# Sixteen-head attention stages: order of the norm sums, a wait of PE, and the place of the low half

## The chip, the cores and the metric

One Trainium2 chip, one core. The metric is the device time of the kernel in microseconds. PE is TensorE, DVE is VectorE, ACT is ScalarE, POOL is GpSimd and SP is SyncE.

## What is computed

The reference runs four blocks, one after the other, over x of 64 sequences x 64 tokens x 256 features (4096 tokens), in float32:

- L0: a layer norm modulated by a condition, attention with 16 heads of 64, then a second norm and a GELU feed-forward.
- L1: an RMS norm, attention with 16 heads of 16, with q and k normalized and turned by a rotary embedding of the positions, then a second RMS norm and a SwiGLU feed-forward.
- L2: a layer norm, attention with 16 heads of 16 with biases and a rotary embedding, then a second norm and a GELU feed-forward, then a gated unit.
- L3: per sequence, two low-rank products with GELU between them.

The part around the change, for L1 and L2:

```python
h = norm(x) * (1 + scale) + shift          # per sequence; L1 takes no mean off, L2 does
q, k, v = split(h @ W_qkv)                  # 16 heads of 16
q, k = rope(q), rope(k)                     # L1 normalizes q and k first
attn = softmax(q @ k.T / 4)                 # 64 x 64 per sequence and head
x = x + gate * ((attn @ v) @ W_out + b_out)
```

## The kernel before, in words

The features lie on partitions and the tokens along the free axis. All 4096 tokens of x stay in SBUF as X. The work runs as eight stages: attention of L0, its feed-forward, attention of L1 (stage 1 here), its feed-forward, attention of L2 (stage 2 here), its feed-forward, the gated unit, and L3. Stages 1 and 2 are one function, `attention12`, called with l = 1 and l = 2. Each runs 8 chunks of 512 tokens, and a chunk is 4 steps of 128 tokens (a tile, two sequences). `step(c, t, p, more, ...)` is written out once for each engine; tt = 4c + t counts the tiles. The order on an engine is the order of the code, and the engines meet only at counting semaphores. In `steps`, a body of chunk c is its steps 1, 2 and 3 and then step 0 of the next chunk, which is called with tail=True. The very first step 0 stands alone (first=True).

Fp32 products that need full accuracy are made of three fp32r products, from a high half (HH, the value rounded by ACT's copy) and a low half (HL, what is left, subtracted by DVE).

A step of PE: the projection of q and k of tile tt + 2 (L1326; for the first tile of a chunk it waits for HL of that chunk, L1321), the scores of tile tt (L1531), in step 1 the mean (`pe_mean`, L337) and in step 3 the variance (`pe_var`, L349: the norm sums over features of a later chunk, as products with a constant matrix), each behind a wait for out_taken (L1537, L1540); then the transposes of the softmax weights of tile tt - 1 (`weights_t`, L1480, in two banks of four), the transposes of q and k of tile tt + 1 (L1467), of the attention's output of tile tt - 2 (L1506), the products for v of tile tt + 2 (L1336), the weighted sum of v for tile tt - 1 (L1494), and the output projection of tile tt - 2 (L1515). The output projection writes the PSUM bank that the norm sums use too. out_taken counts the residual's halves: DVE's `residual` (L1655) takes the projected tile out of that bank. `pe_mean` does something only where the norm takes a mean off (`centred`): in stage 2, not in stage 1.

A step of DVE: the residual of tile tt - 3, in stage 1 the sum of squares of tile tt + 2 (L1379), the maximum of the scores (L1671), the normalization of q and k of tile tt + 2 (in stage 1 three small operations L1385, L1387, L1389 and then L1396; in stage 2 only L1398), scores minus maximum (L1677), in step 1 of stage 2 x minus mean (L360), in step 3 the variance (L365), the lower part of k spread for the next scores (L1645), v of tile tt + 2, the reciprocal and the scaling of the output (L1690, L1693); at the end of step 3 the root's refinement and the norm (L370 to L382), and at the end of step 0 (the tail) the low half HL of the next chunk, that is, the chunk whose first tile PE projects in step 2 (`dve_hl`, L384). L1385's chain also waits for ACT's root of the sums (L1353, L1355).

A step of ACT: in stage 1 the square of q and k (L1348) and the root, the copies of the transposed weights (PTa, L1600), of q and k, and of the output (L1583 to L1587, L1578), the exponential of the scores (L1609), v, and one piece of the norm of a later chunk: in step 1 the square (L276), in step 2 a rounding (L281), in step 3 the logarithm and exponential of the root (L288, L290), in step 0 the high half HH (`act_hh`, L292).

A step of POOL: the rotary embedding of tile tt + 2 (L1405 in stage 1, L1419, L1421, L1424), in step 0 the addition of a whole chunk's residual to X (L1721, from chunk 2 on), in step 1 the sum of squares (L310), in step 2 its low part FB (L314), in step 3 the modulation of the norm (L321, L328), which makes H32, the value that HH and HL split.

`early` (L399) names the chunk whose norm is under way, two chunks ahead, and `late` (L407) the next chunk; at the end of a stage both go over to the feed-forward behind it. Chunk 0 of a stage comes ready from the stage before. For chunk 1, `act_hh` and `dve_hl` are called once by themselves, between the first step 0 and step 1 (L1631, L1706).

Of the kernel before, what the change touches and what calls it, by code (L numbers as in the profile page):

```python
# [20 lines left out]
TL = CH // P  # L21
# [30 lines left out]
def cond_stack_kernel(nc, io):  # L52
    ctx = ExitStack()
    with ctx:
# [1227 lines left out]
        def attention12(st, nxt, l):  # L1282
            if True:
# [165 lines left out]
                with nc.Block() as block:  # L1449
# [7 lines left out]
                    def _(pe):  # L1457
# [60 lines left out]
                        def step(c, t, p, more, tail=False, first=False):  # L1518
                            tt = c * TL + t
                            if ahead(t, more, tail, 2):  # L1520
                                pe_proj(pe, tt + 2, (t + 2) % TL, c + (t + 2) // TL, (p + (t + 2) // TL) % 2, False)
                            if more or not tail:
                                pe.wait_ge(q_sb.h, q_sb.at(tt + 1))
                                pe.wait_ge(ka_sb.h, ka_sb.at(tt + 1)); pe.wait_ge(kd_sb.h, kd_sb.at(tt + 1))
                                pe.wait_ge(s_sub.h, s_sub.at(tt))
                                pe.sem_inc(s_go.h, 1)
                                for g in range(2):
                                    for b in range(2):
                                        for z in range(2):
                                            rows = slice(z * 64, (z + 1) * 64)  # L1530
                                            last = nc.tensor.matmul(SB_[b * T:(b + 1) * T, z, g * 4 * T:(g + 1) * 4 * T],  # L1531
                                                                    QT[t % 2][rows, g, b * T:(b + 1) * T],
                                                                    KB[t % 2][rows, g, b].rearrange("p h k -> p (h k)"), start=True, stop=True)
                                last.then_inc(s_ready.h, 1)
                            f, cc = early(fr, nf, c, more)
                            if t == 1:
                                pe.wait_ge(out_taken.h, out_taken.at(2 * (tt - 2)))  # L1537
                                f.pe_mean(pe, cc)
                            if t == 3:
                                pe.wait_ge(out_taken.h, out_taken.at(2 * (tt - 2)))  # L1540
                                f.pe_var(pe, cc)
                            prev = (t - 1) % TL
                            if not first:
                                weights_t(pe, tt - 1, prev, more or not tail)
                            if ahead(t, more, tail, 1):
                                qk_t(pe, tt + 1, (t + 1) % TL)
                            if past(tt, 2):
                                out_t(pe, tt - 2)
                            if ahead(t, more, tail, 2):
                                pe_v(pe, tt + 2, (t + 2) % TL, c + (t + 2) // TL, (p + (t + 2) // TL) % 2, False)  # L1550
                            if not first:
                                weigh(pe, tt - 1, prev)
                            if past(tt, 2):
                                if t == 1 and f.centred:
                                    pe.wait_ge(f_d.h, f.at(f_d, cc + 1))
                                if t == 3:
                                    pe.wait_ge(f_v.h, f.at(f_v, cc + 1))
                                project(tt - 2, t)
# [11 lines left out]
                    def _(act):  # L1570
# [18 lines left out]
                        def step(c, t, p, more, tail=False, first=False):  # L1589
                            tt = c * TL + t  # L1590
                            prev = (t - 1) % TL
                            if ahead(t, more, tail, 2):
                                act_square(act, tt + 2)
                                if t != 0:
                                    act_root(act, tt + 2)
                            if not first:
                                for i, bank in enumerate((TR_PA, TR_PB)):
                                    act.wait_ge(pt_ps.h, pt_ps.at(2 * tt - 1 + i))
                                    act.wait_ge(o_ps.h, o_ps.at(tt - 1))
                                    nc.scalar.activation(PT[:, 4 * i:4 * i + 4].rearrange("p r q -> p (r q)"), bank[:], ACT.Copy).then_inc(pt_sb.h, 1)  # L1600
                            if ahead(t, more, tail, 2) and t == 0:
                                act_root(act, tt + 2)
                            if ahead(t, more, tail, 1):
                                q_t(tt + 1, (t + 1) % TL)
                            if past(tt, 2):
                                oh(tt - 2, t)
                            if more or not tail:
                                act.wait_ge(s_sub.h, s_sub.at(tt + 1))
                                nc.scalar.activation(SP[t % 2][:], SP[t % 2][:], ACT.Exp, scale=DH1 ** -0.5).then_inc(p_exp.h, 1)  # L1609
                            if ahead(t, more, tail, 2):  # L1610
                                act_v(act, tt + 2, (t + 2) % TL)
                            f, cc = early(fr, nf, c - 1 if tail else c, more)
                            if t == 1:
                                f.act_square(act, cc)
                            if t == 2:
                                f.act_sqh(act, cc)
                            if t == 3 and more:
                                f.act_rstd(act, cc)
                            if tail and more:
                                f.act_hh(act, cc, 1 - p)  # L1620
                            if more < 2 and not first:
                                wt.high(act, 2)
# [5 lines left out]
                        q_t(0, 0)  # L1628
                        fr.act_rstd(act, 1)
                        step(0, 0, 0, 2, first=True)  # L1630
                        fr.act_hh(act, 1, 1)  # L1631
                        steps(act, step)
                        oh(NT - 1, 1)

# [1 line left out]
                    def _(dve):  # L1636
# [24 lines left out]
                        def step(c, t, p, more, tail=False, first=False):  # L1661
                            tt = c * TL + t
# [19 lines left out]
                                f.dve_v(dve, cc)  # L1682
                            if ahead(t, more, tail, 1):
                                spread_k(tt + 1, (t + 1) % TL)
                            if ahead(t, more, tail, 2):
                                dve_v(dve, tt + 2, (t + 2) % TL)
                            if not first:
# [5 lines left out]
                                nc.vector.tensor_tensor(OT[:], ov[:, :, 0:DH1], rs[:].unsqueeze(2).to_broadcast([P, H, DH1]), ALU.mult).then_inc(o_sb.h, 1)  # L1693
                            if t == 3 and more:
                                f.dve_norm(dve, cc)
                            if tail and more:
                                f.dve_hl(dve, cc, 1 - p)

                        for t in range(2):
                            dve_sum(dve, t)  # L1700
# [2 lines left out]
                        spread_k(0, 0)  # L1703
                        step(0, 0, 0, 2, first=True)
                        fr.dve_norm(dve, 1)
                        fr.dve_hl(dve, 1, 1)  # L1706
                        steps(dve, step)
                        for tt in (NT - 2, NT - 1):
                            residual(tt, tt % TL, NCH - 1, 1)
# [419 lines left out]
```

## Time and profile before

| | us |
|---|---|
| median of 3 runs | 2206.26 (2197.68 to 2216.82) |
| the profiled execution, its own time | 2202.69 |
| its span, first to last instruction | 2200.9 |
| PE busy | 1962.6 (89%) |
| DVE busy | 1387.8 (63%) |
| ACT busy | 1016.6 (46%) |
| POOL busy | 825.0 (37%) |
| mean granted clock of TensorE | 0.963 of full speed |

The durations below come from the profiled execution. A busy share is a mean over eight stages with different limits, so the stages have to be read one by one. Idle time of an engine is given in brackets with what ended it.

### The profile page before, as it was taken

What the parts mean: (1) busy time and instruction counts of PE and PEld (TensorE: products, weight loads), DVE (VectorE), ACT (ScalarE), POOL (GpSimd) and SP (SyncE); (2) the same over time, 40 slices, a digit from 0 to 9 for tenths busy, and PEclk for the clock granted to TensorE, in tenths of its full rate; (3) what the DMA queues carried; (4) which work ended last, traced back from release to release, by engine and by line L of the source; (5) the groups of instructions that cost most, each with busy time, mean ns of one, the idle gap of its engine ahead of it and who ended that gap; (6) DMA issues with size and microseconds to landing.
All of it is one profiled execution on the core that took longest, in us unless ns stands there. A gap on an engine that the chain in (4) does not pass through costs nothing. (4 is left out here: it accounts for less than half of the span.)

```text
span 2200.9 us, 40916 instructions
## 1 busy us (share of the span) xinstructions
PE 1962.6 (89%) x15270; PEld 1524.0 (69%) x15270; DVE 1387.8 (63%) x2122; ACT 1016.6 (46%) x1725; POOL 825.0 (37%) x737
## 2 busy tenths in 40 slices
PE   5999999999997998588887799988999889998897
PEld 3788787888875776466666677766776667776674
DVE  3565665666564555488888567758888745553554
ACT  2444343444445665355655433324554556652322
POOL 2211211111013344567767433446677824340000
PEclk7999999999998999799998999999999999999998
DMA  5100000000010000100000000010000000003222
GB/s 176 68 1 2 2 1 2 1 1 1 1 39 25 0 0 1 43 1 2 0 1 1 26 0 0 0 39 2 2 0 1 2 29 0 0 1 104 87 68 77
DMA packets 25860, 44.57 MB, mean 20 GB/s; under 512 B 3952, under 2 KB 11952, under 8 KB 25584
## 3 DMA queue, kind: packets, MB, share of 16 engines
q1 hardware_dynamic: 25712, 42.48, 5.8%
q8 instruction: 107, 1.75, 0.3%
q14 instruction: 41, 0.34, 0.0%
HBM read 36.18 MB, written 6.29 MB: 19 GB/s over the span
## 5 line engine op out<-in xcount | busy, mean ns | idle before, releaser
L1169 DVE TENSOR_TENSOR Glb<-Gfb,Ghb 128x512 fp32r<-128x512 f32 x176 | 164.4, 943 | 101.1 <-ACT Ghb L1120 99.4
L321 POOL TENSOR_TENSOR Tm<-Dv,MOD 128x512 f32<-128x512 f32 x96 | 110.6, 1172 | 252.1 <-DVE Dv L378 163.4
L439 PE MATMUL bank<-HH,W1b 128*128 128x512 f32 x448 | 185.6, 414 | 13.4 <-PEq L1449 7.1
L439 PE MATMUL O<-Ghb,W2b 128*128 128x512 f32 x352 | 143.7, 408 | 47.4 <-DVE Glb L1169 45.7
L441 PE MATMUL bank<-HH,W1b 128*128 128x512 f32 x448 | 178.7, 399 | 0.0
L440 PE MATMUL bank<-HL,W1b 128*128 128x512 f32 x448 | 178.6, 399 | 0.0
L459 POOL TENSOR_TENSOR spare<-RT 128x1 f32<-128x1 f32 x32 | 6.5, 203 | 432.7 <-DVE RT L450 432.7
L310 POOL TENSOR_TENSOR XS<-Tm 128x512 f32<-128x512 f32 x48 | 69.9, 1456 | 220.5 <-ACT Tm L276 220.5
L441 PE MATMUL O<-Ghb,W2b 128*128 128x512 f32 x352 | 138.6, 394 | 0.0
L440 PE MATMUL O<-Glb,W2b 128*128 128x512 f32 x352 | 138.1, 392 | 0.0
L1600 ACT ACTIVATE PTa<-bank 128x512 f32<-128x512 f32 x128 | 69.8, 594 | 123.9 <-PE bank L1480 123.8
L439 PEld LDWEIGHTS O<-Ghb,W2b 128*128 128x128 f32 x352 | 66.3, 188 | 81.3 <-DVE Glb L1169 63.4
L608 PEld LDWEIGHTS bank<-WV,H 128*64 128x64 f32 x2048 | 111.2, 137 | 11.4 <-issue 11.4
L608 PE MATMUL bank<-WV,H 128*64 128x128 f32 x2048 | 118.8, 274 | 0.0
L644 DVE COPY VB<-bank 64x512 f32<-64x512 f32 x64 | 44.5, 695 | 117.7 <-PE bank L608 117.7
L1119 ACT ACTIVATE Gfb<-bank,bias_cols 128x512 f32<-128x512 f32 x128 | 87.8, 686 | 61.3 <-PE bank L441 56.1
L439 PEld LDWEIGHTS bank<-HH,W1b 128*128 128x128 f32 x448 | 87.1, 194 | 36.1 <-issue 17.8
L439 PE MATMUL bank<-HH,WQK 128*128 128x512 f32 x256 | 107.3, 419 | 4.4 <-DVE HL L386 4.4
L628 ACT ACTIVATE VB<-bank 64x512 f32<-64x512 f32 x64 | 37.8, 591 | 157.0 <-PE bank L608 157.0
L1326 PE MATMUL bank<-WQKa,HH 128*128 128x512 f32 x256 | 90.0, 434 | 19.8 <-PEq L1047 9.2
L328 POOL TENSOR_TENSOR H<-Tm,MOD 128x512 f32<-128x512 f32 x96 | 100.6, 1069 | 12.4 <-POOL Tm L321 11.1
L440 PEld LDWEIGHTS bank<-HL,W1b 128*128 128x128 f32 x448 | 87.1, 194 | 21.6 <-issue 3.3
(258 smaller groups left out, 5362.4 us busy)
## 6 DMA issues: line engine op xcount, KB each, us to landing
w<-l_w_dram SPq DMA_DIRECT2D x33, 256.0 KB, 3.5
wm<-w_mods_dram SPq DMA_DIRECT2D x6, 768.0 KB, 5.7
X<-xT_dram SPq DMA_DIRECT2D x16, 256.0 KB, 6.7
out_dram<-XO SPq DMA_DIRECT2D x8, 512.0 KB, 2.7
W2b_f<-l_w_dram SPq DMA_DIRECT2D x11, 256.0 KB, 5.2
WQK_f<-l_wqk_dram SPq DMA_DIRECT2D x8, 256.0 KB, 8.8
W1b_0f<-l_w_dram SPq DMA_DIRECT2D x8, 256.0 KB, 3.5
WV<-l_wv_dram SPq DMA_DIRECT2D x1, 1024.0 KB, 10.2
```

Of the source, the lines that this page charges most:

```text
L310: nc.gpsimd.tensor_tensor(XS[:], Tm[:, 0], Tm[:, 1], ALU.add).then_inc(f_ss.h, 1)
L321: nc.gpsimd.tensor_tensor(Tm[:, k].rearrange("p (b t) -> p b t", t=T), Dv[:, k].rearrange("p (b t) -> p b t", t=T), m, ALU.mult).then_inc( ...
L328: last = nc.gpsimd.tensor_tensor(H32[p][:, k].rearrange("p (b t) -> p b t", t=T), Tm[:, k].rearrange("p (b t) -> p b t", t=T), m, ALU.add)
L439: nc.tensor.matmul(out, w_lo_ap, x_hi, start=first, stop=False)
L440: nc.tensor.matmul(out, w_hi_ap, x_lo, start=False, stop=False)
L441: return nc.tensor.matmul(out, w_hi_ap, x_hi, start=False, stop=last)
L608: last = nc.tensor.matmul(BK[hf][h2 * T:(h2 + 1) * T, b * P:(b + 1) * P], H32[p][:, k, bb * T:(bb + 1) * T], WV[:, k, h2, jj:jj + 2, :], s ...
L644: nc.vector.tensor_copy(VB[(jj // 2) % 2][T:P, 4 * hf:4 * hf + 4, :, 1, :], BK[hf][T:P, :].rearrange("p (b r d) -> p b r d", b=4, r=2)).th ...
L1119: nc.scalar.activation(Gf[m % 2][:], src, ACT.Gelu, bias=bias(0, m))
L1169: nc.vector.tensor_tensor(Gl[m % gb][:], gf, Gh[m % gb][:].bitcast(F32), ALU.subtract).then_inc(g_lo.h, 1)
L1326: last = nc.tensor.matmul(QKB[:], (HH, HL)[xp][p][:, k, t * P:(t + 1) * P], WQK[wp][:, k], start=(i == 0 and k == 0), stop=(i == 2 and k = ...
L1600: nc.scalar.activation(PT[:, 4 * i:4 * i + 4].rearrange("p r q -> p (r q)"), bank[:], ACT.Copy).then_inc(pt_sb.h, 1)
```

## The change

For PE, the transposes of the softmax weights now stand ahead of the norm sums, and in step 1 the wait for out_taken is made only where a mean is written. For DVE, the low half of the next chunk moves from the end of step 0 to step 1, behind the spread of k; in chunk 0, where it is chunk 1's, to the end of step 1. For ACT, the high half of chunk 1 moves from ahead of step 1 of chunk 0 into that step, behind the copy of v.

```diff
@@ PE, step
                             f, cc = early(fr, nf, c, more)
-                            if t == 1:
+                            prev = (t - 1) % TL
+                            if not first:
+                                weights_t(pe, tt - 1, prev, more or not tail)
+                            if t == 1 and f.centred:
                                 pe.wait_ge(out_taken.h, out_taken.at(2 * (tt - 2)))
                                 f.pe_mean(pe, cc)
                             if t == 3:
                                 pe.wait_ge(out_taken.h, out_taken.at(2 * (tt - 2)))
                                 f.pe_var(pe, cc)
-                            prev = (t - 1) % TL
-                            if not first:
-                                weights_t(pe, tt - 1, prev, more or not tail)
                             if ahead(t, more, tail, 1):
                                 qk_t(pe, tt + 1, (t + 1) % TL)
@@ ACT, step and its start
                             f, cc = early(fr, nf, c - 1 if tail else c, more)
+                            if t == 1 and isinstance(c, int) and c == 0:
+                                fr.act_hh(act, 1, 1)
                             if t == 1:
                                 f.act_square(act, cc)
...
                         step(0, 0, 0, 2, first=True)
-                        fr.act_hh(act, 1, 1)
                         steps(act, step)
@@ DVE, step and its start
                             if ahead(t, more, tail, 1):
                                 spread_k(tt + 1, (t + 1) % TL)
+                            lf, lc, lp = late(fr, nf, c, p, more)
+                            lead = isinstance(c, int) and c == 0
+                            if t == 1 and not lead:
+                                lf.dve_hl(dve, lc, lp)
                             if ahead(t, more, tail, 2):
                                 dve_v(dve, tt + 2, (t + 2) % TL)
...
                             if t == 3 and more:
                                 f.dve_norm(dve, cc)
-                            if tail and more:
-                                f.dve_hl(dve, cc, 1 - p)
+                            if t == 1 and lead:
+                                lf.dve_hl(dve, lc, lp)
...
                         fr.dve_norm(dve, 1)
-                        fr.dve_hl(dve, 1, 1)
                         steps(dve, step)
```

## Rows read from the trace of the kernel before

**Rows 1.** Windows: busy us per engine, granted clock, DMA share, GB/s
```profile
969.00:1198.00 229.00, 193.14 (x2198) 152.32 (x2198) 193.01 (x342) 137.35 (x296) 165.64 (x162) 0.93 0.00 1
1540.00:1700.00 160.00, 149.32 (x1773) 115.00 (x1772) 132.73 (x218) 81.32 (x156) 116.30 (x106) 1.00 0.00 1
1046.30:1050.00 3.70, 3.65 (x19) 2.95 (x21) 3.51 (x6) 2.28 (x6) 2.65 (x2) 0.54 0.00 0
```
**Rows 2.** Timeline of PE, stage 1, chunk 3: start, us, instruction, idle before
```profile
1046.35 1.97 PE L1480 MATMUL bank<-ident,SPa 128*128 128x128 f32 x8 [2.42 <-DVE RT L1655]
...
1052.57 0.71 PE L1326 MATMUL bank<-WQKa,HH 128*128 128x512 f32 x2
...
1064.31 0.50 PE L334 MATMUL O<-FB,mean_w 128*128 128x512 f32 x1 [1.20 <-POOL FB L314]
...
1066.17 0.66 PE L1467 MATMUL bank<-ident,QNa 128*128 128x128 f32 x4 [0.25 <-ACT PTa L1600]
```
**Rows 3.** Timeline of DVE, the same chunk, step 1
```profile
1044.24 1.54 DVE L386 TENSOR_TENSOR HL<-H,HH 128x1024 fp32r<-128x1024 f32 x1 [0.53 <-ACT HH L294]
1045.70 0.59 DVE L1655 SCALAR_TENSOR_TENSOR RT<-O,bias_cols,MOD 128x128 f32<-128x128 f32 x2
1046.22 0.67 DVE L1379 TENSOR_REDUCE SSa<-SQa 128x32 f32<-128x512 f32 x1
...
1047.94 1.05 DVE L1385 SCALAR_TENSOR_TENSOR SSa<-SSa 128x32 f32<-128x32 f32 x1
...
1049.57 0.69 DVE L1396 TENSOR_TENSOR QNa<-bank,SSa 128x512 f32<-128x512 f32 x1
...
1051.31 0.68 DVE L1645 TENSOR_TENSOR KBa<-bank,hmask 128x512 f32<-128x512 f32 x1
```
**Rows 4.** Timeline of ACT, the same step
```profile
1044.11 0.58 ACT L1348 ACTIVATE SQa<-bank 128x512 f32<-128x512 f32 x1
...
1047.58 0.60 ACT L1600 ACTIVATE PTa<-bank 128x512 f32<-128x512 f32 x1
```
**Rows 5.** Timeline of POOL, the same step
```profile
1044.77 1.85 POOL L1424 TENSOR_TENSOR QNa<-RAa,RBa 128x384 f32<-128x384 f32 x1
1046.59 2.36 POOL L1721 TENSOR_TENSOR X<-X,RTa 128x1024 f32 x1
...
1051.89 1.01 POOL L1419 TENSOR_TENSOR RAa<-QNa,rope_c 128x384 f32<-128x384 f32 x1 [0.28 <-POOL QNa L1405]
```
**Rows 6.** By line, ns min/median/max: stage 1 (960:1200) twice, then stage 2
```profile
L1385 DVE SCALAR_TENSOR_TENSOR SSa<-SSa x25: 177/182/1057, 961.2 to 1195.6; 128x32 f32<-128x32 f32 x25
...
L1424 POOL TENSOR_TENSOR QNa<-RAa,RBa x24: 990/1026/1855, 968.0 to 1189.5; 128x384 f32<-128x384 f32 x24
...
L386 DVE TENSOR_TENSOR HL<-H,HH x8: 1226/1226/2361, 1499.5 to 1736.2; 128x1024 fp32r<-128x1024 f32 x8
```
**Rows 7.** Timeline of PE, stage 2, chunk 3, step 1
```profile
1600.96 1.98 PE L342 MATMUL O<-X,mean_f 128*128 x4 [1.38 <-DVE RT L1655]
...
1604.14 0.66 PE L1467 MATMUL bank<-ident,QNa 128*128 128x128 f32 x4 [0.33 <-ACT PTa L1600]
...
1607.84 0.71 PE L1326 MATMUL bank<-WQKa,HH 128*128 128x512 f32 x2
```
**Rows 8.** Timeline of DVE, the same step
```profile
1606.15 0.69 DVE L1645 TENSOR_TENSOR KBa<-bank,hmask 128x512 f32<-128x512 f32 x1 [1.45 <-ACT KBa L1587]
```
**Rows 9.** Timelines of PE and DVE, chunk 0 of stage 1, then PE of stage 2
```profile
933.33 1.09 PE L1467 MATMUL bank<-ident,QNa 128*128 128x128 f32 x4 [9.87 <-ACT PTa L1600]
...
937.59 0.72 PE L1326 MATMUL bank<-WQKa,HH 128*128 128x512 f32 x2
...
930.27 1.23 DVE L386 TENSOR_TENSOR HL<-H,HH 128x1024 fp32r<-128x1024 f32 x1 [5.36 <-ACT HH L294]
...
1500.14 1.09 PE L1467 MATMUL bank<-ident,QNa 128*128 128x128 f32 x4 [6.78 <-ACT PTa L1600]
```
**Rows 10.** Timeline of PE, stage 2, chunk 7, step 1
```profile
1739.09 3.64 PE L342 MATMUL O<-X,mean_f 128*128 128x512 f32 x4 [1.97 <-DVE RT L1655]
```

## Prediction

> **What bounds the kernel now.** The change touches only the two 16-head attention stages, stage 1 (897 to 1231 us of the span) and stage 2 (1470 to 1767 us), so I read those and nothing else: first the windows by stage, then PE's timeline through one chunk of each stage, then the timelines of DVE, ACT and POOL beside it. The windows [rows 1] say that stage 1 is not bound by PE: it works 193 of 229 us and its mean granted clock is 0.93. In stage 2 it works 149 of 160 us at a clock of 1.00. PE's timeline of a stage 1 chunk shows where the rest goes [rows 2]. In step 1 PE idles 2.42 us until DVE has taken the projected tile out (the residual), and the eight transposes of the softmax weights then run slowly: 1.97 us. The clock stands at 0.54 from 1046.3 to 1050.0 [rows 1], which is mostly the lower level, 1.2 instead of 2.4 GHz; so 3.7 x 0.46 = 1.7 us are lost on top of the wait. In step 3 PE idles 1.20 us until POOL has written FB, the low part of the squares. DVE's rows show why the residual is late [rows 3]: the low half HL of the next chunk stands ahead of it. DVE waits 0.53 us for ACT's high half and then takes 1.54 us. In stage 2 the step 1 wait is 1.38 us and the clock stays up [rows 7].
>
> **Step 3, norm sums behind the transposes.** In stage 1 the wait for FB stays where it is: the sums start at 1064.31 as now, and the transposes, which now follow them, go into the 1.20 us before. The next group, four transposes of q and k, starts at 1066.17 [rows 2], 1.28 us after the sums' 0.58 are done; these 1.28 us are the transposes and a 0.25 us wait for ACT's copy. So 1.28 is the most that can be won and 0 the least. DVE's root chain hangs on ACT, which gains a little less than PE, so I take 1.1, for each of the 8 chunks. In stage 2 FB is in time, and I take the 0.25 us alone.
>
> **Step 1 of stage 1, wait dropped.** PE is free at 1046.35 - 2.42 = 1043.93. The transposes take 1.03 at full clock (1.28 less 0.25), to 1044.96. Then q and k of the next tile need ACT's first copy PTa. What is late next is a chain through ACT: its square SQa runs from 1044.11 for 0.58 to 1044.69 [rows 4], because the high half is ahead of it. DVE, free at 1044.24 - 0.53 = 1043.71, is through with the residual at 1044.3 and waits for SQa; its sum starts at 1044.72 instead of 1046.22 [rows 3]. The copy came 1.36 after the sum began (1047.58 against 1046.22), so now at 1046.08, plus its 0.60: PE goes on at 1046.7, after 1.7 us idle instead of 2.42. From there a step at full clock takes 3.70 (1604.14 to 1607.84, [rows 7]), so PE is through at 1050.4. The next step began at 1052.57 [rows 2]: 2.1 us won, if nothing else is late.
>
> **The low half in step 1.** Something else is late: step 2 begins with the projection of the next chunk's first tile, which needs the low half, and DVE now writes that in the same step, behind its whole chain. The chain starts 1.5 us earlier, but its first small operation (L1385) is held back by POOL. It took 1.05 us here and 0.18 in the median [rows 3, 6], and it ended at 1048.99, when POOL's addition to X ended: 1046.59 + 2.36 = 1048.95 [rows 5]. In the other direction, POOL's last rope operation took 1.85 beside the low half instead of 1.03 [rows 5, 6]. With the low half gone from there the addition starts 0.83 earlier and ends at 1048.1, and so L1385 ends only about 0.87 earlier. The rest of the chain follows in the distances of now [rows 3]: QNa at 1048.70, KBa at 1050.44 for 0.68, the low half from 1051.1. POOL's RAa starts 2.32 after QNa (1051.89 against 1049.57), so at 1051.0, just ahead, and lasts 1.01. If the low half gets in first, it takes the 1.23 of its shortest rows [rows 6] and ends at 1052.35. Behind RAa it ends at 1053.2; behind one more operation of about 0.66 it ends at 1053.9. I take 1053.2, as for L1385 above. Step 2 then begins 0.65 us later than now (-0.2 to +1.3), and PE has idled 2.8 us before it.
>
> The Trainium skill, page "SBUF — State Buffer", section "Who interferes with whom", says that a DVE instruction with two inputs in SBUF and a GpSimd instruction that reads SBUF shut each other out for a whole instruction, whichever is first. Row L1385 above agrees, to 0.04 us. The stage 2 median of the low half, 1.23, shows that it need not lose. By the rule alone step 2 starts 0.65 later, by the median 0.2 earlier, 4 us apart over the five chunks below.
>
> Idle of 2.42 us was followed by the slow clock (1.7 us), idle of 1.38 was not [rows 1, 2, 7]. After 2.8 us I expect it in two chunks of three, some of it covered: 0 to 1.7, I take 1.0. Chunks 2 to 6 of stage 1 then cost 0.65 + 1.0 - 1.1 = 0.55 each, 2.7 in all (from 7 won to 9 lost: 0.2 + 1.28 and no slow clock, or 1.3 + 1.7 - 1.1). In chunk 1 POOL has no addition, L1385 isn't held, and and only the collision with RAa delays the low half: some 1.1 in step 1 and 1.1 in step 3, 2.2 won. Chunk 0 wins its step 3, 1.1. Chunk 7 has no projection in step 2, so nothing of PE waits for the low half: 2 won.
>
> **Step 1 of stage 2.** The order changes to transposes, wait, mean. The transposes cover the wait: 1.38, and the 0.33 us wait for ACT's copy goes too [rows 7], so q and k start 1.71 earlier, and PE is through at 1606.1 instead of 1607.84. DVE has no small operations here. KBa waits for ACT's copies of k and moves with them, from 1606.15 to 1604.44 [rows 8]; some 0.6 later, at 1605.0, it is the low half's turn. POOL is in its rope there, with operations of some 1 us by stage 1's rows [rows 5, 6], and the rows of the low half run from 1.23 to 2.36 [rows 6]. It ends between 1606.2 and 1607.4, and step 2 starts 0.5 to 1.6 earlier; I take 0.9. With step 3's 0.25 that is 1.15 for each of chunks 1 to 6: 6.9. In chunk 7 the 1.97 us idle is followed by a slow mean of 3.64 instead of 1.98 [rows 7, 10], and no projection follows: 3.6 at most, I take 3. Chunk 0 gives 0.25.
>
> **The starts.** In step 1 of chunk 0 ACT's high half waits for POOL, and with it all copies behind it; PE idles 9.87 us in stage 1 and 6.78 in stage 2 [rows 9]. Both halves now go to the end of that step. PE then waits at step 2 instead, where it needs the low half: it can't come before POOL's H and the high half, so at best at 931.5 as now (930.27 + 1.23), 6.0 us ahead of the projection at 937.59. But DVE first has the step's own work, some 7 us from 924.9 (930.27 - 5.36), and the slow stretch now falls on step 2. Between 6.0 won and 1.7 lost I take 1.0 won. In stage 2 DVE's subtraction of the mean needs that same H, and stands ahead of the low half: 1.3 won to 1 lost, I take 0.
>
> **Sum.** Stage 1: 1.0 + 1.1 + 2.2 - 2.7 + 2.0 = 3.6 us won. Stage 2: 0 + 0.25 + 6.9 + 3.0 = 10.1. Together 13.7, so 2202.7 - 13.7 = 2189.0 for the profiled execution. The median of the three runs is 3.6 above that execution, so I forecast 2206.3 - 13.7 = 2192.6, rounded 2192. Its own range is 2182 to 2204: 24 won, if chunks 2 to 6 of stage 1 go to their better bound (7 instead of -2.7), or 2 won, if they lose all 9 and stage 2 a little less clearly than I take it.
>
> **Rivals.** *The port stands free.* If L1385 slips past the addition, it ends at 1044.72 + 1.72 + 0.18 = 1046.62 [rows 3, 6], 2.4 earlier than now. If the low half slips past the rope too, it runs from 1049.6 to 1050.85, and PE waits only 0.45 us for it, too short for the slow clock. Chunks 2 to 6 then win 1.7 + 1.1 = 2.8 each (14 instead of -2.7), and stage 2 some 0.6 more in six (3.6): 34 us, 2172. For it speaks the 1.23 median, against it L1385, which was held in the shown chunk to the end of the addition.
>
> *The low half chills PE: slower.* If the low half loses against two POOL operations in every chunk, PE idles 3 us ahead of step 2 in stage 1 and about 2 in stage 2, and each time the clock falls. Stage 1 then loses 1.3 + 1.7 - 1.1 = 1.9 in six chunks, 11.4, and stage 2 0.2 + 1.7 - 0.25 in six, 9.9; the starts lose 1.7, the last chunks win 5: 18 us slower, 2224. It decides where idle ahead of the projection passes 2 us, since 1.97 was followed by the slow clock and 1.38 was not [rows 7, 10]. Against it: in stage 2 it needs two losses.
>
> *The waits only move.* Stage 1 breaks even in all its terms and stage 2 keeps only its last chunk and step 3, since the low half costs what the transposes cover: 0 + 3 + 1.75, some 5 us won, 2201.
>
> **How the numbers follow.** Forecast 0.55, port free 0.22, chill 0.13, moved waits 0.10. The range runs from 2170 to 2214: it holds the forecast, the moved waits and the free port, and leaves out the chill and a tail. One per cent is 22 us, about what a measurement can tell from no change. Faster by more: 0.22 of the free port and a tail of the forecast, 0.26 in all; slower by more: part of the chill, 0.06; the rest, 0.68, within 1%.
>
> **What would show it.** Right: no wait of PE for the residual; in step 3 of stage 1 the transposes ahead of the sums; in step 1 of stage 1 a wait of about 1.7 us for PTa; ahead of step 2 a new wait of PE for HL, 2 to 3 us in stage 1 and 0.2 to 1.3 in stage 2, often with a clock near 0.5 behind it; L1385 still near 1 us. Wrong: no wait for HL (the port was free), or a slow clock behind HL in stage 2 too (the chill), or middle chunks of stage 1 shorter than now by over 1 us.

## The result, and the profile after

The median went from 2207.53 us (2197.68 to 2216.82, 20 runs) to 2198.94 (2192.98 to 2204.29, 20 runs): a ratio of 0.9966, interval 0.9954 to 0.9978, or some 7.5 us less (the medians differ by 8.6). That is faster, as forecast, within 1% and inside the range, but only a little more than half of the 13.7 us forecast. The profiled execution took 2199.36 (before 2202.69), its span is 2197.5 (before 2200.9) and the mean granted clock 0.961 (before 0.963). Before's profiled execution lies 4.8 below its median and after's 0.4 above, so the lengths read from these two show only 3.3 of the 8.6.

The lines of the code have moved: L1655 of before is now L1656, L1645 is L1646, L1671 is L1672, L1677 is L1678 and POOL's addition L1721 is L1725.

The windows of after, by stage (us, busy us of PE, PEld, DVE, ACT and POOL, granted clock, DMA share, GB/s), beside [rows 1]; the last two lie in step 2 of chunk 4 of stage 1 and in step 2 of chunk 0 of stage 2:

```profile
971.00:1205.00 234.00, 192.49 (x2173) 146.68 (x2169) 203.77 (x343) 138.08 (x298) 173.66 (x167) 0.94 0.00 1
1540.00:1700.00 160.00, 153.30 (x1807) 118.00 (x1808) 142.15 (x233) 83.96 (x159) 120.62 (x110) 1.00 0.00 1
1091.00:1094.00 3.00, 2.86 (x7) 1.83 (x7) 1.64 (x6) 0.00 (x0) 2.92 (x4) 0.50 0.00 0
...
1504.90:1508.50 3.60, 3.57 (x14) 2.36 (x18) 0.00 (x0) 0.00 (x0) 1.10 (x1) 0.50 0.00 0
```

In stage 2 PE now works 153 of 160 us instead of 149. In stage 1 it works no larger share than before, and DVE is busy for longer: 204 of 234 us instead of 193 of 229. Where the time went is read from PE's timeline: a step begins with its first projection (L1326), and a stage ends with the first product of the feed-forward (L439). Lengths in us:

| part | before | after | won | forecast |
|---|---|---|---|---|
| stage 1, start to step 1 of chunk 2 | 105.36 | 100.42 | 4.9 | 4.3 |
| stage 1, chunks 2 to 6 | 195.78 | 199.57 | -3.8 | -2.7 |
| stage 1, from step 1 of chunk 7 | 36.59 | 36.63 | 0.0 | 2.0 |
| stage 2, start to step 1 of chunk 1 | 57.91 | 60.14 | -2.2 | 0.25 |
| stage 2, chunks 1 to 6 | 206.52 | 197.86 | 8.7 | 6.9 |
| stage 2, from step 1 of chunk 7 | 36.53 | 39.03 | -2.5 | 3.0 |

The two stages together won 5.0 us in these two executions, and the rest of the span, which has the same code, lost 1.6.

PE's timeline of after, stage 1, chunk 4, a chunk like that of [rows 2]:

```profile
1081.68 1.09 PE L1480 MATMUL bank<-ident,SPa 128*128 128x128 f32 x8
1084.55 0.66 PE L1467 MATMUL bank<-ident,QNa 128*128 128x128 f32 x4 [1.77 <-ACT PTa L1600]
...
1091.14 1.22 PE L1326 MATMUL bank<-WQKa,HH 128*128 128x512 f32 x2 [2.65 <-DVE HL L386]
...
1104.05 0.50 PE L334 MATMUL O<-FB,mean_w 128*128 128x512 f32 x1
```

The wait of 2.42 for the residual is gone, the transposes take 1.09 instead of 1.97, and step 3 has no wait for FB any more. In their place stands a wait of 2.65 for the low half ahead of step 2, and behind it the clock is at 0.50. DVE and POOL show who made the low half late:

```profile
1081.57 0.60 DVE L1656 SCALAR_TENSOR_TENSOR RTa<-O,bias_cols,MOD 128x128 f32<-128x128 f32 x2
1082.67 0.69 DVE L1379 TENSOR_REDUCE SSa<-SQa 128x32 f32<-128x512 f32 x1 [0.50 <-ACT SQa L1348]
...
1084.40 1.70 DVE L1385 SCALAR_TENSOR_TENSOR SSa<-SSa 128x32 f32<-128x32 f32 x1
...
1088.42 0.68 DVE L1646 TENSOR_TENSOR KBa<-bank,hmask 128x512 f32<-128x512 f32 x1
1089.02 1.99 DVE L386 TENSOR_TENSOR HL<-H,HH 128x1024 fp32r<-128x1024 f32 x1
```
```profile
1083.67 2.38 POOL L1725 TENSOR_TENSOR X<-X,RT 128x1024 f32 x1
...
1088.92 1.01 POOL L1419 TENSOR_TENSOR RAa<-QNa,rope_c 128x384 f32<-128x384 f32 x1 [0.20 <-POOL QNa L1405]
1089.88 2.29 POOL L1421 TENSOR_TENSOR RBa<-QNa,rope_s 128x192 f32<-128x192 f32 x2
```

L1385, which takes 0.18 when it is free [rows 6], ends with POOL's addition: 1086.10 and 1086.05. The low half begins while RAa runs (to 1089.93) and ends 1.08 later; RBa, whose two operations took 1.31 one step before, then takes 2.29. So it went in chunks 2 to 6, where L1385 took 1.58 to 1.72; the wait for PTa was 1.67 to 1.82 in three of them, as forecast, and 0.71 and 0.73 in the two whose step 0 already ended on the slow clock.

PE's timeline in stage 2: chunk 3, step 1, beside [rows 7], and step 2 of chunk 0:

```profile
1600.10 1.88 PE L342 MATMUL O<-X,mean_f 128*128 x4
1601.85 0.65 PE L1467 MATMUL bank<-ident,QNa 128*128 128x128 f32 x4
...
1606.49 0.73 PE L1326 MATMUL bank<-WQKa,HH 128*128 128x512 f32 x2 [0.75 <-DVE HL L386]
...
1504.93 1.22 PE L1326 MATMUL bank<-WQKa,HH 128*128 128x512 f32 x2 [7.82 <-DVE HL L386]
```

Both waits of [rows 7], 1.38 and 0.33, are gone; 0.75 for the low half is what is left of them, and the clock stays at 1.00. In chunk 0 the wait of 6.78 for PTa [rows 9] has become one of 7.82 for the low half.

### The profile page after: what moved, and what is told of

It is laid out like the page before. It is cut to its first block and busy times, and to the rows that moved or that the text cites. A ratio compares the mean times of both kernels' runs of the same rounds, so it can differ in the third digit from the quotient of the medians.

```text
span 2197.5 us, 40906 instructions
## 1 busy us (share of the span) xinstructions
PE 1965.3 (89%) x15270; PEld 1522.6 (69%) x15270; DVE 1405.1 (64%) x2122; ACT 1016.2 (46%) x1725; POOL 828.5 (38%) x737
## 5 line engine op out<-in xcount | busy, mean ns | idle before, releaser
L439 PE MATMUL bank<-HH,W1b 128*128 128x512 f32 x448 | 185.9, 415 | 13.4 <-PEq L1449 7.1
L439 PE MATMUL O<-Ghb,W2b 128*128 128x512 f32 x352 | 143.9, 409 | 47.9 <-DVE Glb L1169 46.0
L1326 PE MATMUL bank<-WQKa,HH 128*128 128x512 f32 x256 | 96.9, 463 | 47.1 <-DVE HL L386 28.7
L439 PEld LDWEIGHTS O<-Ghb,W2b 128*128 128x128 f32 x352 | 66.4, 189 | 81.1 <-DVE Glb L1169 63.0
L439 PEld LDWEIGHTS bank<-HH,W1b 128*128 128x128 f32 x448 | 87.1, 194 | 36.0 <-issue 17.8
L439 PE MATMUL bank<-HH,WQK 128*128 128x512 f32 x256 | 107.3, 419 | 4.5 <-DVE HL L386 4.5
L328 POOL TENSOR_TENSOR H<-Tm,MOD 128x512 f32<-128x512 f32 x96 | 100.6, 1068 | 12.4 <-POOL Tm L321 11.2
```

The costliest lines, as they stand in the source:

```text
L328: last = nc.gpsimd.tensor_tensor(H32[p][:, k].rearrange("p (b t) -> p b t", t=T), Tm[:, k].rearrange("p (b t) -> p b t", t=T), m, ALU.add)
L439: nc.tensor.matmul(out, w_lo_ap, x_hi, start=first, stop=False)
L1326: last = nc.tensor.matmul(QKB[:], (HH, HL)[xp][p][:, k, t * P:(t + 1) * P], WQK[wp][:, k], start=(i == 0 and k == 0), stop=(i == 2 and k = ...
```

## The experiments

The first theory: the order of PE (transposes first, no needless wait) wins, the place of the low half takes part of that back in stage 1, and the start edit matters little. The rival: the low half's new place is what wins, since it frees DVE at the start of step 1. The parts were run one by one. The table has the lengths of the profiled executions, parts as above (stage 1: start, chunks 2 to 6, chunk 7; stage 2: start, chunks 1 to 6, chunk 7):

| kernel | stage 1 | start | 2 to 6 | 7 | stage 2 | start | 1 to 6 | 7 |
|---|---|---|---|---|---|---|---|---|
| before | 337.73 | 105.36 | 195.78 | 36.59 | 300.96 | 57.91 | 206.52 | 36.53 |
| after | 336.62 | 100.42 | 199.57 | 36.63 | 297.03 | 60.14 | 197.86 | 39.03 |
| e1_order | 330.98 | 104.84 | 190.80 | 35.34 | 294.50 | 57.71 | 198.89 | 37.90 |
| e2_low_half | 336.98 | 102.45 | 197.64 | 36.89 | 297.36 | 57.90 | 200.74 | 38.72 |
| e3_start | 337.19 | 104.97 | 195.65 | 36.57 | 303.57 | 59.72 | 206.36 | 37.49 |
| e4_low_half_s2 | 326.14 | 99.90 | 190.89 | 35.35 | 296.53 | 58.45 | 197.96 | 40.12 |
| e5_weights_later | 332.15 | 99.89 | 199.52 | 32.74 | 287.71 | 58.10 | 197.93 | 31.68 |
| e6_add_later | 329.67 | 101.05 | 193.93 | 34.69 | 293.99 | 58.06 | 197.96 | 37.97 |
| e7_best | 328.96 | 102.39 | 193.13 | 33.44 | 289.17 | 58.88 | 198.59 | 31.70 |
| e8_best_hl2 | 327.27 | 102.94 | 190.91 | 33.42 | 289.22 | 59.83 | 197.89 | 31.50 |

These are single executions, up to 7.4 us off the median of their kernel (e2_low_half 7.4 below, e3_start 7.3 above). Where two kernels have the same code in a part, the lengths differ by up to 0.2 us in the middle chunks of stage 2 and in chunk 7 of stage 1. Elsewhere they differ by more: by 2.2 in chunks 2 to 6 of stage 1 (e7_best and e8_best_hl2), by some 2 at the start of stage 2 (the same new start took 58.06 to 60.14, the same old one 57.71 to 59.83), by 3 at the start of stage 1 (99.90 in e4_low_half_s2, 102.39 in e7_best, 102.94 in e8_best_hl2), and by up to 2 in chunk 7 of stage 2 (36.53 in before and 37.49 in e3_start; 39.03 in after, 40.12 in e4_low_half_s2 and 37.97 in e6_add_later). Smaller differences there say nothing.

**e1_order: PE's part of the change alone.**

```diff
-                            if t == 1:
+                            prev = (t - 1) % TL
+                            if not first:
+                                weights_t(pe, tt - 1, prev, more or not tail)
+                            if t == 1 and f.centred:
...
-                            prev = (t - 1) % TL
-                            if not first:
-                                weights_t(pe, tt - 1, prev, more or not tail)
```

> PE's part alone (transposes ahead of the norm sums, wait only where a mean is written); the low half stays at the end of step 0, the starts as before. Theory: the low half's move is what costs the middle chunks of stage 1, and the order is what wins. Stage 1 (first projection to the first product of the stage behind, 337.7 us before): step 3 wins some 1.2 a chunk, step 0 gives 0.8 of it back, step 1 still waits for ACT's copy at the same moment: 334 to 337. Stage 2 (301.0 before): 1.37 in step 1 and 0.25 in step 3 of six chunks and no wait for the low half: 291 to 293, unless the last chunk hangs on POOL. Together 10 to 13 us won, about 2195. Rival: the chunks are paced by DVE and POOL, so that order alone wins nothing: stages of 337 and 300, about 2206.

Measured: 2194.91 against 2205.27, ratio 0.9949 (0.993 to 0.9967), some 11 us won. The order alone wins more than the whole change: by the medians 4 us (the intervals of the two ratios overlap), by the stages' lengths 8.2; chunks 2 to 6 of stage 1 alone are 8.8 shorter than in after. Stage 1 came out shorter than the 334 to 337 expected, stage 2 (294.5) longer than the 291 to 293, since its last chunk did hang on POOL (37.9). In stage 1 step 1 also got shorter, which had not been expected: 10.96 and 12.53 in turn instead of 11.5 to 13.9.

**e2_low_half: the low half in step 1 from chunk 1 on, and nothing else.**

```diff
+                            lf, lc, lp = late(fr, nf, c, p, more)
+                            lead = isinstance(c, int) and c == 0
+                            if t == 1 and not lead:
+                                lf.dve_hl(dve, lc, lp)
...
-                            if tail and more:
-                                f.dve_hl(dve, cc, 1 - p)
```

> The low half in step 1 alone, chunk 1's own and PE's order as before. Theory: in stage 1 the low half is late behind POOL's addition and rope, PE waits over 2 us for it ahead of step 2 and the clock falls: middle chunks 1 to 2 us longer, stage 1 about 344 (337.7 before). In stage 2 PE's wait for the residual goes and a wait of 0.7 for the low half comes: stage 2 296 to 299 (301.0 before). Together 2 to 5 us slower. Rival: the low half finds its place in step 1 without a cost, and the residual's wait of 2.4 us is won: stage 1 about 325, 15 us faster.

Measured: 2209.18, ratio 1.0012 (0.9999 to 1.0026): no gain by itself, which rules out the rival. Stage 2 came out as expected; stage 1 was not longer, but 337.0 instead of the 344 expected. Its step 1, with PE's timeline of chunk 3:

```profile
1046.21 1.09 PE L1480 MATMUL bank<-ident,SPa 128*128 128x128 f32 x8 [0.71 <-DVE RT L1655]
...
1054.81 0.73 PE L1326 MATMUL bank<-WQKa,HH 128*128 128x512 f32 x2 [2.67 <-DVE HL L386]
```

The wait for the residual is still there (0.71), and yet step 1 takes 12.38, 12.42, 12.38, 12.07 and 11.97 us in chunks 2 to 6, where after has 12.38, 12.42, 12.37, 12.06 and 11.97. With the low half in step 1, the step's length doesn't depend on PE's order at all.

**e3_start: chunk 1's two halves in step 1 of chunk 0, and nothing else.**

```diff
+                            if t == 1 and isinstance(c, int) and c == 0:
+                                fr.act_hh(act, 1, 1)
...
-                        fr.act_hh(act, 1, 1)
...
+                            if t == 1 and isinstance(c, int) and c == 0:
+                                fr.dve_hl(dve, 1, 1)
...
-                        fr.dve_hl(dve, 1, 1)
```

> The starts alone (both halves of chunk 1 inside step 1 of chunk 0). Theory: the waits of 9.87 and 6.78 us move to the projection of step 2, behind the low half, and the clock falls there: stage 1 wins 3 (334 to 335), stage 2 loses 2 to 2.5 (303), together within 1 us of before. Rival: the waits are won: some 10 to 16 us faster.

Measured: 2203.13, ratio 0.9989 (0.9976 to 1.0002). In stage 1 step 2 of chunk 0 comes 4.4 us earlier (35.75 instead of 40.19), but steps 1 and 2 of chunk 1, in the old order, take 2.7 us more, so only 0.5 of an expected 3 is left. (The profiled execution, 2210.45, is the slowest of its twelve.) Stage 2 is 2.6 us longer, as expected, though 1.8 of that stands at its start, where the same code scatters by 2.

**e4_low_half_s2: the change, with the low half back at its old place in stage 1.**

```diff
-                            if t == 1 and not lead:
+                            if t == 1 and not lead and l == 2:
...
+                            if tail and more and l == 1:
+                                f.dve_hl(dve, cc, 1 - p)
```

> The whole change, but in stage 1 the low half of chunk 2 and later stays at the end of step 0. Theory: stage 1 loses its wait for the low half ahead of step 2 (2.2 to 2.7 us in five chunks) with the slow clock behind it, and keeps a wait for ACT's copy in step 1: 329 to 334 (336.6 with the change), stage 2 as with the change, 297; about 2194 to 2197 in all. Rival: the cost in stage 1 is not the low half's but the slow step 0 (DVE's root chain) and the chunks' pace: stage 1 336 to 338 and no gain over the change.

Measured: 2189.3, ratio 0.993 (0.991 to 0.995): some 15 us won, more than the 2194 to 2197 expected. Stage 1 is 10.5 us shorter than in after, 8.7 of it in chunks 2 to 6. That is what the low half costs there once the order is changed: e1_order, which leaves it at its old place too, has 190.80 there against 190.89. The start edit looks worth more here than alone, 99.90 against 104.84 in e1_order for the first part of stage 1; but the same code took 102.39 and 102.94 in e7_best and e8_best_hl2, so 2 to 5 us is all that can be said.

**e5_weights_later: the change, with POOL's low halves of the next stage's weights kept out from between the last rotary embeddings.**

```diff
-                            if more < 2 and not first:
-                                wt.low(pool, 2)
+                            if more < 2 and not first and t in (1, 2):
+                                wt.low(pool, 2 if more or t == 1 else wt.all())
```

> The whole change, with POOL's low halves of the next stage's weights (two at the end of each step from chunk 6 on) only in steps 1 and 2, so that none stands between the norm's modulation and the two last rope groups. Theory: in the last chunk of stage 2 PE waits 2.71 and 3.81 us for POOL's rope, because POOL's chain (modulation, weights, rope, addition, weights, rope) sets the end there; without the weights in it the rope comes 2.5 and 5 to 6 us earlier, both waits and the slow clock behind the second go: chunk 7 of stage 2 from 39.0 to 33 or 34 us, of stage 1 from 36.6 to 34 to 36; some 5 to 7 us faster than the change. Rival: what is late in chunk 7 is the low half on DVE and the clock: chunk 7 stays at 38 to 39.

Measured: 2186.93 against 2204.44, ratio 0.9927 (0.9899 to 0.9955), 16 us won, some 8 to 12 more than by the change alone, where 5 to 7 were expected. Chunk 7 takes 32.74 instead of 36.63 in stage 1 and 31.68 instead of 39.03 in stage 2. POOL's timeline in chunk 7 of stage 2, first of after, then of e5_weights_later:

```profile
1725.89 2.04 POOL L321 TENSOR_TENSOR Tm<-Dv,MOD 128x512 f32<-128x512 f32 x2 [2.62 <-DVE Dv L378]
...
1730.01 2.52 POOL L204 TENSOR_TENSOR W2b<-W2b_f,W2b 128x512 fp32r<-128x512 f32 x2
...
1736.49 2.36 POOL L1725 TENSOR_TENSOR X<-X,RTa 128x1024 f32<-128x1024 f32 x1
1738.81 3.48 POOL L204 TENSOR_TENSOR W2b<-W2b_f,W2b 128x512 fp32r<-128x512 f32 x2
...
1745.01 1.26 POOL L1424 TENSOR_TENSOR QNa<-RAa,RBa 128x512 f32<-128x512 f32 x1
```
```profile
1721.85 2.04 POOL L321 TENSOR_TENSOR Tm<-Dv,MOD 128x512 f32<-128x512 f32 x2 [2.61 <-DVE Dv L378]
...
1730.01 2.36 POOL L1725 TENSOR_TENSOR X<-X,RTa 128x1024 f32<-128x1024 f32 x1
...
1736.10 1.26 POOL L1424 TENSOR_TENSOR QNa<-RAa,RBa 128x512 f32<-128x512 f32 x1
```

The chain stood in before as well:

```profile
1730.78 2.05 POOL L321 TENSOR_TENSOR Tm<-Dv,MOD 128x512 f32<-128x512 f32 x2 [3.48 <-DVE Dv L378]
...
1749.93 1.27 POOL L1424 TENSOR_TENSOR QNa<-RAa,RBa 128x512 f32<-128x512 f32 x1
```

From the modulation to the end of the last rotary embedding POOL needs 20.42 us in before, 20.38 in after and 15.51 here. PE waits for that embedding (after, then e5_weights_later):

```profile
1736.58 0.66 PE L1467 MATMUL bank<-ident,QNa 128*128 128x128 f32 x4 [2.71 <-POOL QNa L1424]
...
1746.33 1.12 PE L1467 MATMUL bank<-ident,QNa 128*128 128x128 f32 x4 [3.81 <-POOL QNa L1424]
...
1747.80 1.93 PE L1494 MATMUL O<-VBa,PTa 128*64 128x34 f32 x32
```
```profile
1730.10 0.66 PE L1467 MATMUL bank<-ident,QNa 128*128 128x128 f32 x4 [0.27 <-POOL QNa L1424]
...
1737.42 0.66 PE L1467 MATMUL bank<-ident,QNa 128*128 128x128 f32 x4 [1.38 <-POOL QNa L1424]
```

So POOL, busy for 38% of the whole span, bounds the last chunk of stage 2 in after. In stage 1 its chain goes from 21.67 us to 19.21.

**e6_add_later: the change, with POOL's addition of stage 1 moved from step 0 to step 1, behind the sum of squares.** POOL's chunks are written out for this in stage 1.

```diff
-                            if tail and past(tt, 2 * TL):
+                            if tail and past(tt, 2 * TL) and (l == 2 or c == NCH):
                                 add(c - 2, p)
                             if t == 1:
                                 f.pool_ss(pool, cc)
+                            if t == 1 and l == 1 and c >= 2:
+                                add(c - 2, p)
```

> The whole change, with POOL's addition of the residual to X in stage 1 moved from step 0 to step 1, behind the sum of squares, from chunk 2 on (POOL's chunks written out for that). Theory: L1385 of step 1 is held by that addition (1.70 us where 0.18 is usual), and with it the low half and PE's next projection: L1385 back to about 0.2, the low half 1 to 1.5 us earlier, PE's wait for it 1.0 to 1.7 instead of 2.2 to 2.7, the slow clock behind it gone in most chunks: chunks 2 to 6 of stage 1 from 199.6 to 188 to 194 us, the whole 5 to 10 us faster than the change. Rival: DVE waits there for ACT's root or for something else: L1385 ends where it did, chunks 2 to 6 within 2 us of 199.6.

Measured: 2194.11, ratio 0.9949 (0.9935 to 0.9963), some 4 to 5 us faster than the change, where 5 to 10 were expected. Chunks 2 to 6 of stage 1 take 193.93 instead of 199.57. The timelines of DVE and POOL, chunk 4:

```profile
1080.45 0.18 DVE L1385 SCALAR_TENSOR_TENSOR SSa<-SSa 128x32 f32<-128x32 f32 x1
...
1083.54 1.88 DVE L386 TENSOR_TENSOR HL<-H,HH 128x1024 fp32r<-128x1024 f32 x1
...
1089.88 1.48 DVE L1385 SCALAR_TENSOR_TENSOR SSa<-SSa 128x32 f32<-128x32 f32 x1
```
```profile
1088.94 2.37 POOL L1725 TENSOR_TENSOR X<-X,RT 128x1024 f32<-128x1024 f32 x1
```

L1385 of step 1 is back at 0.18, the low half comes early enough that PE waits 1.0 us or less for it, step 2 takes 7.9 us in chunks 2 to 5, and step 1 10.6 to 11.0 instead of 12.0 to 12.4. The hold has moved with the addition: it now takes L1385 of step 2 (1.48, ended at 1091.36, the addition at 1091.31), and with it step 3 takes 9.2 to 9.5 in chunks 2 to 5 instead of 8.1. So the addition is what holds step 1 in after, and where it is put it holds something.

**e7_best and e8_best_hl2: the parts that won, together.** e7_best has e1_order's edit, e5_weights_later's edit and the start edit for stage 1 alone; the low half stays at the end of step 0. e8_best_hl2 moves it to step 1 in stage 2 as well.

```diff
+                            if t == 1 and isinstance(c, int) and c == 0 and l == 1:
+                                fr.act_hh(act, 1, 1)
...
+                        if l == 2:
+                            fr.act_hh(act, 1, 1)
```

> PE's order in both stages, the start's halves inside step 1 in stage 1 only, the low half at the end of step 0 as before, and POOL's weights only in steps 1 and 2 of the last two chunks. Theory (the parts that won, without those that lost): stage 1 326.1 as in e4 and less 1 to 2 for POOL, stage 2 294.5 as in e1 and less 3 to 5: some 20 us below before, ratio 0.990 to 0.992. Rival: the parts overlap, so that it is no better than e4 (0.993).

> e7 with the low half of chunk 2 and later in step 1 in stage 2. Theory: with the order changed the residual's wait is covered already, so the low half's move is worth only some 1 us over six chunks of stage 2: within 2 us of e7. Rival: the move is what wins in stage 2, 4 us or more faster than e7.

Measured: 2180.74, ratio 0.9887 (0.9867 to 0.9908), and 2181.39, ratio 0.9895 (0.9874 to 0.9916). Both are some 23 to 24 us faster than before and some 16 to 18 faster than after, and can't be told apart. The 0.9887 is a little better than the 0.990 to 0.992 expected, though stage 1 of e7_best takes 329.0 instead of the 324 to 325; stage 2, with 289.2, won the 3 to 5 expected from POOL and a little more. As for e8_best_hl2, the theory held: once the order is changed, the low half's move is worth 0.7 us in chunks 1 to 6 of stage 2.

## Why the prediction was right and wrong

**Chunks 2 to 6 of stage 1: the chain held, one term was missing.** The forecast was 0.65 later, 1.0 of slow clock and 1.1 won in step 3. Step 1 came out 12.38, 12.42 and 12.37 us in chunks 2 to 4 (before 11.92, 11.75, 11.53), so 0.5 to 0.8 later, by the chain that was told: L1385 held to the end of the addition, the low half behind RAa. In chunks 5 and 6 step 1 was shorter instead, by 1.0 and 1.9, so over the five it won 0.9. Step 2 lost 1.3 in three chunks, 2.4 in one and 0.1 in the last (slow in before too, 9.14): 6.4 in all where 5 were forecast, since the slow clock came in five chunks of five, not two of three. Step 3 won 5.0 of 5.5. Missing was step 0, which lost 0.8 in four of the five chunks, 3.3 in all: PE gained 1.2 in step 3, but DVE's root chain only some 0.4, so that PE waits 1.5 for the output's copy instead of 0.7. The prediction had "DVE's root chain hangs on ACT, which gains a little less than PE" and took 0.18 off for it; it was 0.8. In chunk 4 the chain begins 1.0 earlier in its step, and 0.7 of that goes in DVE's L372, which now meets POOL's L1424:

```profile
1110.14 1.39 DVE L372 TENSOR_TENSOR V<-V,V 128x512 f32<-128x512 f32 x1
```
```profile
1109.63 1.35 POOL L1424 TENSOR_TENSOR QNa<-RAa,RBa 128x384 f32<-128x384 f32 x1
```

Alone L372 takes 0.69, as in the middle chunks of before. That e1_order has the long L372 (1.38 to 1.40) and the loss in step 0 too (9.6 to 9.9 instead of 9.0) puts it with the order, not with the low half.

**Chunk 7, the step that failed.** "Chunk 7 has no projection in step 2, so nothing of PE waits for the low half: 2 won", and in stage 2 "3.6 at most, I take 3". Measured were 0.0 and -2.5, so 7.5 of the 8.7 us between the forecast and the profiled stages are these two terms; with the spread of the same code, the second was between -1.4 and -3.6. Both looked only at what PE waited for (the residual, and the slow mean behind it), not at who was next in the row: POOL's chain of modulation, weights, rotary embeddings and addition.

In stage 2 it takes 20.42 us in before (1730.78 to 1751.20), 20.40 in e1_order and 20.38 in after, and PE's time is given back as waits for POOL, 2.71 and 3.81. The loss on top has two parts. PE's step 1 began 3.68 us after POOL's modulation in before (1734.46) and 2.52 after it now (1728.41): 1.2. The modulation hangs on the norm sums, and these now come 3.96 us into step 3 instead of 2.58. All runs agree, with 2.50 to 2.55 wherever the order is changed and 3.53 and 3.67 in e2_low_half and e3_start, where it is not. The other 1.4 comes behind POOL's chain, from whose end to the end of the stage it is 21.2 instead of 19.8. There the idle of 3.81 is followed by slow products (L1494 takes 1.93 instead of 1.08), but the same code took 22.3 in e4_low_half_s2 and 20.1 in e6_add_later, so the size of this part stays open.

In stage 1 nothing was won because the last rotary embedding ends 16.7 us after the start of step 1 in both kernels, and POOL's chain takes 21.67 in both. There POOL holds DVE and DVE then holds POOL. PE and DVE of after:

```profile
1204.99 0.63 PE L1467 MATMUL bank<-ident,QNa 128*128 128x128 f32 x4 [2.65 <-ACT PTa L1600]
...
1211.12 1.09 PE L1531 MATMUL S<-KBa,QTa 64*64 64x256 f32 x16 [2.21 <-DVE KBa L1646]
...
1215.07 0.66 PE L1467 MATMUL bank<-ident,QNa 128*128 128x128 f32 x4 [1.83 <-POOL QNa L1424]
```
```profile
1204.80 1.75 DVE L1385 SCALAR_TENSOR_TENSOR SSa<-SSa 128x32 f32<-128x32 f32 x1
1206.57 0.93 DVE L1387 SCALAR_TENSOR_TENSOR SSa<-SSa 128x32 f32<-128x32 f32 x1
1207.54 0.92 DVE L1389 SCALAR_TENSOR_TENSOR SSa<-SSa 128x32 f32<-128x32 f32 x1
```

The three small operations end with POOL's addition and with its next two operations on the weights (1206.49, 1207.46 and 1208.41). Before had the same three holds (1.86, 0.92 and 0.92), and in stage 2 a wait of 1.30 for POOL's last rotary embedding, so both were there to be read. e5_weights_later shows the bound by lifting it in both stages (3.9 and 7.4 us). In stage 1 e1_order and e4_low_half_s2, which have the low half at its old place, win 1.25, all of it behind POOL's chain (18.7 to the end of the stage instead of 19.9). e5_weights_later, with the low half at the new place, has 18.5 there, so what sets this end stays open.

**The starts.** In stage 1 the forecast of 1.0 for the start edit was low: the wait that was 9.87 is 3.44 for PTa and 3.10 for the low half, step 2 comes 4.4 us earlier and loses 1.3 to the slow clock, so 3.1 won. DVE's own work ahead of the low half cost less than was allowed for: the low half ended 35.70 us into the stage, 1.6 behind the best possible 34.09. The rest of chunk 0 then won 0.3 for 1.1 and chunk 1 won 1.4 for 2.2, as step 0 loses there too. So the sum, 4.9 for 4.3, was near by luck. In stage 2 the 0 forecast can't be called wrong or right: after lost 2.2, but e4_low_half_s2, e5_weights_later and e6_add_later, with the same code there, 0.2 to 0.5. What is sure is that step 2 of chunk 0 runs on the slow clock behind 7.82 us of idle (10.22 us long instead of 7.72), so that nothing of the earlier step 1 is left.

**Chunks 1 to 6 of stage 2.** 8.7 for 6.9: step 1 won 6.1 where 5.4 were forecast, the low half coming 0.45 to 1.05 behind PE; step 3 won 2.7 instead of 1.5. In step 1 either edit wins by itself: the low half alone 6.5, the order alone 4.8, both together 6.1. Step 3's gain is the order's (2.8 in e1_order). Over the six chunks e1_order has 7.6, the low half alone 5.8, both 8.7. Their gains overlap because both cover the same wait, the residual's.

**The rivals.** *The port stands free* is out: L1385 was held in the chunks of stage 1. The Trainium skill, page "SBUF — State Buffer", section "Who interferes with whom", says that a DVE instruction with two inputs in SBUF and a GpSimd instruction that reads SBUF contend, and that the one that issues second is blocked until the other is done; the runs agree, with 1.70 us beside the addition and 0.18 without it in e6_add_later. *The low half chills PE* came true in stage 1 alone: idle of 2.2 to 2.7 us and the slow clock in chunks 2 to 6 there, idle of at most 1.05 and no slow clock behind it in chunks 1 to 6 of stage 2. *The waits only move* gave the nearest total, some 5 us, but by other terms: the middle of stage 2 won more than it allowed, and chunk 7 lost instead of winning.

## What to carry to other kernels

Work that is moved to just ahead of its consumer spends its slack, so look first at what holds up the operations ahead of it there: in [rows 3] the low half was done 6.8 us before PE's projection needed it, and at the new place it cost some 9 to 10 us of stage 1. Read the last iteration of a stage by itself, since an engine with a small busy share can bound it, and there a wait that is removed only becomes a longer wait for that engine. Two edits that cover the same wait don't add up, so time each alone.

## What the runs showed of the hardware that had not been expected

The clock did not follow the length of the idle alone. In before, idle of 2.42 and 2.56 us ahead of the transposes of stage 1 was followed by slow ones (1.97 each). Where the idle was 2.22 and 2.35, the transposes still ran at full clock (1.09), and the granted clock fell to 0.50 only some 1 us after they began. In after it was the same ahead of step 2: idle of 2.23 was followed by a slow projection at once (1.22), while behind idle of 2.66 and 2.32 (chunks 2 and 5) the first projection ran at full clock (0.72 and 0.73) and the clock fell some 1 us after it began. Idle of 1.5 ahead of step 0's output projection was followed by such a fall in chunks 2 and 5, and not in 3 and 4. And in chunk 7 of after, idle of 2.65 and 2.21 (stage 1) and of 2.71 (stage 2) was followed by no fall at all: the clock stays at 1.00 for the next 4 us. What decides this wasn't tried.

A tiny operation can pay as much for POOL as a large one: L1385 works on 128 x 32 values, and went from 0.18 to 1.70 us beside POOL's addition, with the whole chain of q and k behind it. In chunk 7 three such operations in a row were each held by one operation of POOL. Of operations of POOL that stand back to back, the low half let the first through (RAa, 1.01 as always) and held up the second (the first RBa, 1.65 instead of 0.68).
